# A new order of the attention drain and the last scan part, with five gated chunks folded on GpSimd

## What was changed

The gates of part 0 all run on GpSimd ahead of the last part's work, and for chunks 0 to 4 GpSimd then adds the upper eight states of the gated chunk to the lower eight, so that TensorE sums half as many. The scans of part 0 run in other places of VectorE's drain, all ahead of those of the last part. On TensorE the sums of part 0 move behind the drain, the last part's `u` products follow one another over five banks instead of three, and the token means, the transposes of the ffn weight and two small groups of products change places. The diff, cut:

```diff
+def folded(p, i):
+    return p < LAST and i < 5
...
-    fw_ps, c_ps, out_ps, var_ps, fT_ps = bank[3], bank[4], bank[5], bank[6], bank[1]
-    mean_ps = bank[0][0:NQ, 3 * P:3 * P + 1]
-    u_ps = [[misc if i == 0 else bank[3] if i % 2 else bank[6] for i in range(NCH[0])],
-            [(misc, bank[6], bank[3])[i % 3] for i in range(NCH[LAST])]]
+    fw_ps, c_ps, out_ps, var_ps, fT_ps = bank[1], bank[4], bank[5], bank[6], bank[1]
+    mean_ps = bank[3][0:NQ, 0:1]
+    U_BANKS = 5
+    u_ps = [[misc, bank[0]] + [bank[3] if i % 2 or i == 2 else bank[6] for i in range(2, NCH[0])],
+            [(misc, bank[6], bank[3], bank[4], bank[5])[i % U_BANKS] for i in range(NCH[LAST])]]
... GpSimd
-                    pool.tensor_tensor(dA[p][:, h, s], hs[p][:, h, s], bcr[p][:, 1, s, :], ALU.mult).then_inc(s_gP, 1)
+                    gated = pool.tensor_tensor(dA[p][:, h, s], hs[p][:, h, s], bcr[p][:, 1, s, :], ALU.mult)
+                    if folded(p, i):
+                        link(gated)
+                        low, high = slice(s.start, s.start + NS[p] // 2), slice(s.start + NS[p] // 2, s.stop)
+                        gated = pool.tensor_tensor(dA[p][:, h, low], dA[p][:, h, low], dA[p][:, h, high], ALU.add)
+                    gated.then_inc(s_gP, 1)
...
-            for i in range(6):
+            for i in range(NCH[0]):
                 tail(0, "gate", i)
...
-            tail(0, "gate", 6)
             tail(LAST, "seed", 1)
             tail(LAST, "dta", 4)
             tail(LAST, "dta", 5)
-            tail(0, "gate", 7)
... ScalarE: fw of the last part moved from behind the decays to ahead of "square"
... VectorE
             tail(0, "scan", 1)
             low_of_group(TILES - 1, 0)
+            tail(0, "scan", 2)
             low_of_group(TILES - 1, 1)
...
             low_of_group(TILES - 1, 3)
-            tail(0, "scan", 2)
             tail(0, "scan", 3)
+            tail(0, "scan", 4)
             for k in range(3):
                 normalize_o(TILES - 1, k)
-            tail(0, "scan", 4)
             add_out(TILES - 2)
+            tail(0, "scan", 5)
+            tail(0, "scan", 6)
             add_out(TILES - 1)
-            tail(0, "scan", 5)
+            tail(0, "scan", 7)
...
-            tail(0, "scan", 6)
-            tail(LAST, "scan", 0)
-            tail(0, "scan", 7)
...
-            tail(LAST, "mean", 0)
-            for i in range(5, 8):
+            for i in range(NCH[LAST]):
                 tail(LAST, "scan", i)
...
             tail(LAST, "ffn_quant", 0)
+            tail(LAST, "mean", 0)
... TensorE, waits
 "fw"    -  pe.wait_ge(s_scan[LAST], 6)
         +  pe.wait_ge(s_ptL, NG * TILES)
 "rows"  -  pe.wait_ge(s_bL, NP)
         +  pe.wait_ge(s_scan[LAST], 4)     
 "mean"  -  pe.wait_ge(s_dxL, NP)
         +  pe.wait_ge(s_y, NP)
 "u", part 0: u 1 waits for the first exponential of the last tile, u 2 for the last,
         u 3 for scan 2, u 4 for o of tile 6, u 5 to u 7 for the scan two before
 "u", last part
-                        pe.wait_ge(s_scan[0], NCH[0] - 2 if i == 0 else NCH[0] - 1 if i == 1 else NCH[0])
+                        pe.wait_ge(s_scan[0], NCH[0])
-                        wait(pe, s_scan[p], i - 2)
+                        wait(pe, s_scan[p], i + 1 - U_BANKS)
 "reduce"
-                    for s0 in range(s.start, s.stop, per):
+                    stop = s.start + NS[p] // 2 if folded(p, i) else s.stop
+                    for s0 in range(s.start, stop, per):
... TensorE, the new order of drain and last part
+            tail(0, "u", 1)
             transpose_group(last, 0)
-            tail(0, "u", 1)
             pv_group(last - 1, 3)
+            tail(0, "u", 2)
             for g in range(1, NG):
                 transpose_group(last, g)
             pv_group(last, 0)
-            tail(0, "u", 2)
             tail(0, "u", 3)
             pv_group(last, 1)
-            pv_group(last, 2)
             transpose_o(last - 1)
             tail(0, "u", 4)
+            pv_group(last, 2)
+            project_v(last - 1)
             pv_group(last, 3)
-            project_v(last - 1)
-            tail(0, "reduce", 0)
+            project_out(last - 1)
+            tail(0, "u", 5)
             transpose_o(last)
-            project_out(last - 1)
+            tail(0, "u", 6)
+            tail(LAST, "fw", 0)
             project_v(last)
-            tail(0, "u", 5)
-            tail(0, "u", 6)
-            tail(0, "reduce", 1)
+            tail(0, "u", 7)
             project_out(last)
             tail(LAST, "project", 0)
-            ...
+            for i in range(6):
+                tail(0, "reduce", i)
+            tail(LAST, "dtx_cols", 0)
+            tail(0, "reduce", 6)
+            tail(0, "reduce", 7)
+            for i in range(NCH[LAST]):
+                tail(LAST, "u", i)
+            tail(LAST, "rows", 0)
-            for i in (0, 1, 4, 2, 5, 3, 6, 7):
+            for i in (0, 1, 2, 3, 4, 5, 6, 7):
                 tail(LAST, "reduce", i)
             tail(LAST, "y_proj", 0)
             tail(LAST, "ffn_quant", 0)
+            tail(LAST, "mean", 0)
```

More of the change, by code:

```diff
@@ L910, in _ @@
                 act_decays(i)
-            tail(LAST, "fw", 0)
             tail(LAST, "ffn_quant", 0)
@@ L1088, in tail @@
                     dve.wait_ge(s_mean, 1)
-                    mark(dve.tensor_tensor(out_mean[:], mean_ps, xmv[:, 0:1], ALU.add))
+                    link(dve.tensor_tensor(out_mean[:], mean_ps, xmv[:, 0:1], ALU.add))
                 if name == "y":
@@ L1287, in transpose_group @@
                     wait(pe, s_ptL, NG * t + g - 1)
+                if t == TILES - 1 and g == 2:
+                    pe.wait_ge(s_scan[0], 2)
                 for k in range(n):
@@ L1393, in tail @@
                     pe.wait_ge(s_fwq, QUANT_OPS)
-                    pe.wait_ge(s_scan[LAST], 6)
+                    pe.wait_ge(s_ptL, NG * TILES)
                     for k in range(4):
@@ L1399, in tail @@
                 if name == "rows":
-                    pe.wait_ge(s_bL, NP)
+                    pe.wait_ge(s_scan[LAST], 4)
                     for h in range(2):
                         pe.matmul(c_ps[NQ * h:NQ * h + NQ, 0:HW], rc[:, h, :], ident[:], start=True, stop=False)
-                        pe.matmul(out_ps[0:NQ, HW * h:HW * h + HW], rc[:, h, :], ident[:], start=h == 0, stop=False)
                 if name == "mean":
-                    pe.wait_ge(s_dxL, NP)
+                    pe.wait_ge(s_y, NP)
                     for m in range(PAIRS):
@@ L1423, in tail @@
                         if i == 1:
+                            pe.wait_ge(s_exp, NG * (TILES - 1) + 1)
+                        if i == 2:
                             pe.wait_ge(s_exp, NG * TILES)
-                        if i == 2:
+                        if i == 3:
+                            pe.wait_ge(s_scan[0], 3)
+                        if i == 4:
                             pe.wait_ge(s_o, TILES - 1)
-                        wait(pe, s_scan[0], i - 1)
+                        if i >= 5:
+                            pe.wait_ge(s_scan[0], i - 1)
                     else:
-                        pe.wait_ge(s_scan[0], NCH[0] - 2 if i == 0 else NCH[0] - 1 if i == 1 else NCH[0])
+                        pe.wait_ge(s_scan[0], NCH[0])
                         pe.wait_ge(s_xD[p], 1)
-                        wait(pe, s_scan[p], i - 2)
+                        wait(pe, s_scan[p], i + 1 - U_BANKS)
                     u = pe.matmul(u_ps[p][i][:], dtx_cols[p][:, P * h:P * h + P], b_diag[p][g], start=True, stop=p < LAST)
@@ L1443, in tail @@
                     if p < LAST and i == 0:
-                        pe.wait_ge(s_ptL, NG * TILES)
+                        pe.wait_ge(s_wdT, 1)
                     if p == LAST and i == half[0]:
@@ L1448, in tail @@
                     pe.wait_ge(*gate_done(p, i))
-                    for s0 in range(s.start, s.stop, per):
+                    stop = s.start + NS[p] // 2 if folded(p, i) else s.stop
+                    for s0 in range(s.start, stop, per):
                         last = pe.matmul(red_ps[p][h], ident[:], dA[p][:, h, s0:s0 + per], start=i == half[0] and s0 == s.start,
-                                         stop=i == half[-1] and s0 + per == s.stop)
+                                         stop=i == half[-1] and s0 + per == stop)
                     if i == half[-1]:
@@ L1464, in tail @@
                     last.then_inc(s_yp, 1)
+                    for h in range(2):
+                        pe.matmul(out_ps[0:NQ, HW * h:HW * h + HW], rc[:, h, :], ident[:], start=h == 0, stop=False)
                     for h in range(2):
@@ L1541, in _ @@
             pv_group(last, 0)
-            tail(0, "u", 2)
             tail(0, "u", 3)
             pv_group(last, 1)
-            pv_group(last, 2)
             transpose_o(last - 1)
             tail(0, "u", 4)
+            pv_group(last, 2)
+            project_v(last - 1)
             pv_group(last, 3)
```

(19 more changed lines are left out.)

## The computation

```python
x = x + xattn(layernorm(x), ctx_768)          # 16 heads, 64 queries, 1601 keys
# state-space layer: 256 channels, 64 states, 64 tokens
def step(h, inp):
    dt, bt, ct, xt = inp
    h = exp(dt[..., None] * A) * h + dt[..., None] * bt[:, None, :] * xt[..., None]
    return h, einsum('mdn,mn->md', h, ct)     # the gated sum over the states
x = x + out_proj(y + x * D)                   # of the normalized x
x = x + ffn(layernorm(x))                     # 256 x 256, both operands rounded to fp6 blocks
```

## Baseline

| | |
|---|---|
| median of 3 runs | 167.36 us (167.36 to 167.53) |
| the profiled execution | 168.09 us |
| its span, slowest core | 166.5 us (163.5 to 166.5 over the cores) |
| busy, share of the span | PE 87%, DVE 57%, ACT 46%, POOL 37% |
| mean granted TensorE clock, by core | 0.909 (core 0), 0.918 to 0.928 (others) |

### Profiler output for the unedited kernel

How to read it: one execution, slowest core, us unless ns; L and a number is a source line. 1 busy time by engine, 2 the same in 40 slices (tenths; PEclk the granted TensorE clock), 3 DMA queues, 4 the chain that set the end, 5 groups by cost and what they waited for, 6 DMA issues and landing times.

```text
span 166.5 us, 3492 instructions; the slowest of 8 cores (163.5 to 166.5 us)
## 1 busy us (share of the span) xinstructions
PE 144.1 (87%) x969; PEld 128.6 (77%) x969; DVE 94.6 (57%) x214; ACT 76.5 (46%) x217; POOL 61.8 (37%) x87
## 2 busy tenths in 40 slices
PE   5842999899999999999999997889989959999423
PEld 5732898799898999999999995878987748897210
DVE  1263654769448439467537277177545696492541
ACT  3133068866547644543453764771225769110010
POOL 4055034660400300000207399934419999500000
PEclk9965599999999999999999999999996985599975
DMA  3999999700000000000006200000003400000000
GB/s 85 210 291 307 316 289 237 151 0 0 4 0 0 6 0 4 4 0 0 4 0 168 86 4 0 2 2 0 4 0 90 168 2 0 0 0 0 4 4 16
DMA packets 6289, 10.23 MB, mean 61 GB/s; under 512 B 925, under 2 KB 3902, under 8 KB 6142
## 3 DMA queue, kind: packets, MB, share of 16 engines
q1 hardware_dynamic: 6270, 10.00, 21.7%
HBM read 9.92 MB, written 0.08 MB: 60 GB/s over the span
## 4 chain that ended last, share of the span: by engine, by line
PE 70%; issue 7%; DMA 5%; DVE 5%; ACT 4%; POOL 3%; SPq 3%; POOLq 0%; DVEq 0%; ACTq 0%
PE bank L1450 11%; PE bank L1309 9%; PE bank L1290 6%; DMA decay<-wq 5%; PE bank L1311 4%; PE bank L1432 4%; PE bank L1271 4%; PE bank L1280 3%; PE bank L1274 3%; PE bank L1281 3%; PE bank L1277 3%; PE bank L1360 3%; POOL decay L414 2%; PE bank L1343 2%; PE bank L1346 2%
## 5 line engine op out<-in xcount | busy, mean ns | idle before, releaser
L1309 PE MATMUL bank<-rows,ptH 128*128 128x386 f32 (+1 forms) x104 | 33.7, 376 | 1.0 <-DVE qpL L946 0.7
L722 ACT ACTIVATE ptH<-bank 128x384 fp32r<-128x384 f32 (+1 forms) x32 | 16.4, 518 | 21.8 <-PE bank L1290 21.8
L1311 PE MATMUL bank<-rows,ptL 128*128 128x194 f32 (+1 forms) x104 | 26.3, 253 | 0.0
L960 DVE TENSOR_REDUCE cmax<-bank 128x1 f32<-128x384 f32 (+2 forms) x32 | 18.1, 566 | 13.5 <-PE bank L1281 13.4
L971 DVE TENSOR_TENSOR ptL<-bank,ptH 128x384 fp32r<-128x384 f32 (+1 forms) x32 | 18.7, 587 | 11.7 <-ACT ptH L722 11.5
L1077 DVE TENSOR_TENSOR_SCAN state<-decay,bank 128x512 f32<-128x512 f32 x16 | 18.9, 1209 | 6.0 <-PE bank L1435 3.9
L1309 PEld LDWEIGHTS bank<-rows,ptH 128*128 128x128 f32 (+1 forms) x104 | 19.6, 189 | 1.5 <-issue 1.5
L1311 PEld LDWEIGHTS bank<-rows,ptL 128*128 128x128 f32 (+1 forms) x104 | 19.9, 191 | 0.1
L1450 PE MATMUL bank<-decay,ident 128*128 128x256 f32 x64 | 19.1, 440 | 0.0
L714 ACT ACTIVATE prob<-bank,nmax 128x384 f32<-128x384 f32 (+2 forms) x32 | 17.3, 593 | 0.7 <-DVE nmax L964 0.6
L1290 PE MATMUL bank<-ident,prob 128*128 128x128 f32 (+1 forms) x104 | 16.6, 276 | 0.0
(11 more groups left out here) (245 smaller groups left out, 276.6 us busy)
## 6 DMA issues: line engine op xcount, KB each, us to landing
decay<-wq SPq DMA_DIRECT2D x4, 256.0 KB, 8.5
decay<-wk SPq DMA_DIRECT2D x4, 256.0 KB, 8.9
wo_s<-wo SPq DMA_DIRECT2D x1, 1024.0 KB, 8.6
bcr<-bc_scratch SPq DMA_DIRECT2D x2, 512.0 KB, 4.4
ct<-bc_scratch SPq DMA_DIRECT2D x2, 512.0 KB, 4.5
state<-ctxT SPq DMA_DIRECT2D x4, 192.0 KB, 6.5
bcr<-ctx SPq DMA_DIRECT2D x2, 288.0 KB, 10.0
state<-ctxT SPq DMA_DIRECT2D x2, 256.0 KB, 5.6
```

The source lines that it names most:

```text
L722: act.activation(ptH[i % PT_BUFS][:, 0:n, :], pt_of(t, g)[:, 0:n * P].rearrange("p (n q) -> p n q", n=n), ACT.Copy).then_inc(s_ptH, 1)
L960: ins = dve.tensor_reduce(cmax[:, t % 2, c:c + 1], bank[c][:, 0:n], AX.X, ALU.max)
L1309: pe.matmul(o_of(t)[:, 0:RW], ptH[i % PT_BUFS][0:m, k, :], rows[0:m, k0 + k, :], start=k0 + k == 0, stop=False)
L1311: last = pe.matmul(o_of(t)[:, 0:RH], ptL[i % PT_BUFS][0:m, k, :], rows[0:m, k0 + k, 0:RH], start=False, stop=k0 + k == KT - 1)
```

## Forecast, written ahead of the run

TensorE was taken to bound the end behind the last drain step. Sums ending near 149.3 instead of 153.75, with the 12.7 us behind them unchanged, gave 167.36 - 4.4 = 163.0 us, range 160.3 to 166.2.

## Timing with the edit

The kernel now needs 2.8% less time.

The changed kernel takes 162.63 us (median of 4 runs, 162.34 to 163.82) against 167.44 us (167.36 to 167.71): a ratio of 0.9723, 95% interval 0.9673 to 0.9774, 4.8 us between the medians. The profiled execution, the longest of the four, took 163.82 us with a span of 162.3 us on its slowest core, core 5.

A forecast was written before the change was run, and what follows sets the result against it.

The forecast's parts named there:

- TensorE bounds the end: Behind the last drain step: TensorE's u products, means (1.80 us) and sums form the chain; the last scan waited 1.34 us for u.
- the drain brings half a microsecond: Drain ahead of the last part: ends about half a microsecond earlier, helping the last scan start near 140, some 5 us earlier.
- the last part's decays end 2.5 us earlier: Last part's decays: two gates (1.28 us each) leave GpSimd's queue ahead of them, so they end 2.5 us earlier, near 139.7.
- the last part's sums begin with GpSimd's first gate near 137: Last part's 32 sum records on TensorE: 15 by about 144 at low clock, 17 in 4 us, ending near 149.3, not 153.75.
- the means fit beside VectorE's quantization: Behind the last sum: the moved token means fit beside VectorE's quantization, so the 12.7 us there stay.
- The folds: Five GpSimd additions take ten of TensorE's 64 sum records, 2.3 us; estimated 0.65 us each, mostly in GpSimd's waits for scans.
- The way to a slower end: Clock falls sooner, part 0's 22 sum records run at 0.47 each, scans start 4 us late: about 168.5 us; slower 0.09.

## Looking back

### Why the prediction was right

Forecast were 163.0 us and a range of 160.3 to 166.2; measured 162.63. The mechanism was right; that the time came within 0.4 us is in part luck, as several terms were off and offset one another.

The main cause: TensorE bounds the kernel between the attention's last residual addition and the last sum over the states, and the change takes work and waits out of that stretch and out of the drain ahead of it (the last attention tile's work behind the loop). In the profiled executions the drain got 1.5 us shorter and the stretch 1.9 us in the median of the cores, 3.5 where it was longest (27.77 against 31.27). The piece that was shown to bring something by itself is the token means, sixteen tiny products that stood between others for 1.80 us. Moving them alone in the old kernel made it 2.1 us faster (ratio 0.9874, 0.9819 to 0.9929); putting them alone back into the new one cost 2.1 us (0.985 against 0.9723, with intervals of about 0.004 and 0.005 to either side). Scans and decays were as they had been when the means went back, so it is the work that TensorE still has ahead of it that sets the end, and not the last scans. TensorE is not the limit at every step: in both kernels one scan of 1.2 us stands in the chain, between two of the products that make the scans' input (`u`).

- That TensorE bounds the end, and the old order makes scans wait for `u`: right. Before, the last scan waited 1.34 us for its product; after, 0.23 us for a decay. Restoring the last part's old order, with the drain as changed and with the folds (GpSimd's additions that halve what TensorE sums for five chunks), gave 1.0028 of the old time: the whole gain was lost.
- That the drain brings half a microsecond: mis-sized. From the last tile's exponentials to the last residual addition all cores took 16.54 to 16.59 us before and 15.07 to 15.09 after, 1.5 us less, with the folds and without them; folds alone in the old order brought 0.65 us of it. Eight records of sums stood in the drain before and none after. So the sums that left the drain, and its new order, bring it; the two were not run apart.
- That the last part's decays end 2.5 us earlier, near 139.7: this step failed. They ended at 141.72 against 142.21. GpSimd did lose two gates of its queue, but ScalarE stood 3.02 us behind the copy of the transposed columns, for which TensorE had first to run the sums of part 0, at a clock of 0.50. Counted from the last residual addition, the decays ended 20.0 to 20.1 us behind it on seven cores, later than before (19.6). On core 4, where the clock was higher meanwhile (0.68 from 122 to 126 and 0.93 from 126 to 132, against 0.50 and 0.87 on core 0), they ended after 18.4 us, and the last sum came 24.90 us behind the addition instead of 27.3. The last scan began at 141.90, not near 140, and 3.6 us earlier than before instead of 5.
- That the last part's sums begin with GpSimd's first gate near 137, get through 15 of 32 records at the low clock by 144, then wait some for the last gates and end near 149.3: the end is right, 149.35, and two errors in it offset each other. The sums started at 139.19, so that some nine records were done by 144 (an estimate from 2.01 us for four); but TensorE waited for no gate at all, where the forecast had left about 1.3 us for that (149.3 less 144 and the 4 us of 17 records). The clock came as foreseen, 0.64 from 136.5 to 146 and 1.00 behind. As no gate was waited for, the missed decays cost nothing.
- That the means fit beside VectorE's quantization: right. From the last sum to the output the changed kernel took 9.60 us in the median of the cores, against 9.89.
- The folds: an estimated 0.65 us each, measured 0.73. That they hide in GpSimd's waits for scans is right: it stood idle for 10.5 us in such waits between the gates before, and for 2.3 us after. Their worth was not a sum of records, though. Taking them alone out of the changed kernel cost 2.8 us (0.9889 against 0.9723, with intervals of about 0.005 to either side); put alone into the old one they brought nothing (1.0064, 1.0014 to 1.0115). In the old order four of the ten records saved lay ahead of the last residual addition, and TensorE's granted clock then fell earlier: 0.69 and 0.64 from 122 to 126 and from 126 to 132 us on core 1, where it had been 1.00. In the new order all 22 records of part 0 stand ahead of the last part's products, much of them at the low clock (7.84 us), and the ten that are saved would stand there too.
- The way to a slower end, that the clock falls sooner and the first scan of the last part comes 4 us late: half of it came. The clock was 0.50 from 124 to 130, and the scan started 12.1 us after the last residual addition (133.78 less 121.67) instead of 9.9 (132.50 less 122.57). It did not decide: what was taken from between the products was more, and the clock came back while the last sums ran (0.90 from 144 to 146 us, 1.00 behind).

The edits are not additive: leaving out the folds cost 2.8 us and the old order of the last part, means and all, 5.1 (by the ratios), 7.9 together against the 4.6 of the whole. A likely reason is what the new order costs by itself, with all sums of part 0 behind the drain and much of them at the low clock; that is not shown, as it has no run of its own. The transposes of the ffn weight, which left the chain ahead of the last sums (0.93 us), were not run apart either.

GpSimd is the slower engine for the fold: the Trainium skill, "GPSIMD Engine Reference", section "Engine selection", calls two-input elementwise work there about 2x slower than on VectorE. The trace agrees: a gate took 1.27 us on GpSimd and 0.68 on VectorE. It was right all the same, as GpSimd had those waits for scans to put the folds in.

### What to carry to other kernels

Where an engine runs a dependent sequence in written order, look for work that nothing needs until later (here sixteen tiny products for a mean) standing between its links: moving that alone brought 2.1 us, nearly half of what the whole rearrangement of five engines did. Judge a saving by the stretch in which its records run, and by the clock granted there: the same folds brought nothing in the old order and 2.8 us in the new one. When a queue of a third engine is freed, follow it to the next wait in the order written; ScalarE here met TensorE's sums before it met the earlier decays.

### What the runs showed of the hardware

With less work for TensorE its clock fell earlier. With ten sum records fewer in the old kernel, four of them ahead of the last residual addition, the granted clock was 0.62 to 0.86 in 122 to 126 us over the eight cores (0.69 on core 1); in the kernel before it was 0.98 to 1.00 there on six cores, and 0.80 and 0.71 on cores 4 and 5. The stretch to the last sum took 1.0 us more in the median, though its longest was shorter (30.90 against 31.27). The kernel before had a low clock in that stretch on three of its cores by itself: 31.27 us on cores 0, 4 and 5, with a clock of 0.73 in 126 to 132 on core 0, and 29.13 to 29.18 on the five others. That it is the missing work that made the clock fall was not tried apart. The Trainium skill, "TensorE: Matmul & The Clock Gate", Part 1, says that "the default state is throttled, and activity releases the throttle"; the trace agrees in so far as the clock came back, in the changed kernel, while TensorE worked without a gap (0.50 from 140 to 144, 1.00 from 146). It also stood at 0.50 from 124 to 130 while TensorE worked without a gap.
